# Two reorderings in the second phase of a decoder kernel: the cross product ahead of the selection on VectorE, the short spectra ahead of the turned weights on TensorE

### What is the reference?

```python
def _autocorrelation(Q, K, V):                       # Q: the tile x; K = V: the context; H = 8, L = 64
    ...
    qf = jnp.fft.fft(q, axis=2)
    kf = jnp.fft.fft(k, axis=2)
    corr = jnp.fft.ifft(qf * jnp.conj(kf), axis=2).real
    topk = int(C * np.log(L))                        # 8
    w, idx = jax.lax.top_k(corr.transpose(0, 1, 3, 2), topk)
    w = jax.nn.softmax(w, axis=-1)
    pos = jnp.arange(L)[:, None]
    out = jnp.zeros_like(v)
    for i in range(topk):
        g = jnp.minimum(idx[:, :, None, :, i] + pos, L - 1)
        out = out + w[:, :, None, :, i] * jnp.take_along_axis(v, g, axis=2)
    return out.transpose(0, 2, 1, 3).reshape(B, L, D)

x = _layernorm(x + _L0_attn_ref(x, L0_attn_w_gate, L0_attn_w_up, L0_attn_w_down), axis=-1)
x = _layernorm(x + _L0_xattn_ref(x, ctx_4096, ctx_4096), axis=-1)
x = _layernorm(x + _L0_ffn_ref(x, L0_ffn_W, L0_ffn_b, L0_ffn_A, L0_ffn_Bmat, L0_ffn_LiMEs), axis=-1)
```

### Which lines change?

On VectorE, `cross_product()` of iteration m is issued ahead of `delay_picks()` (the selection) instead of behind it. On TensorE, `spectra(m, p)` is issued ahead of `turn_weights()` instead of behind it. No operation is added, removed or resized, and all waits stay with their operations. Iteration 16 has neither the cross product nor the short spectra, and its selection stands elsewhere, so nothing moves within it.

```diff
@@ TensorE, iteration2
                 if b:
                     correlation()
+                if a:
+                    spectra(m, p)
                 if c:
                     turn_weights()
-                if a:
-                    spectra(m, p)
                 if beside:
                     beside()
@@ VectorE, iteration2
                 if d and not b:
                     split_x2()
+                if a:
+                    cross_product()
                 if b and not (isinstance(m, int) and m == NT):
                     delay_picks()
-                if a:
-                    cross_product()
                 if isinstance(m, int) and m == NT:
```

### What did one profiled run look like?

The page is one execution under the profiler, slowest core; times in us unless marked ns, Lnnn a source line. Parts: engine busy times, 40 slices in busy tenths (PEclk is TensorE's granted clock), DMA queues, the critical chain, the costliest instruction groups (busy, mean ns, idle before and its releaser), DMA issues.

```text
span 648.4 us, 10577 instructions
## 1 busy us (share of the span) xinstructions
PE 609.5 (94%) x3064; PEld 472.6 (73%) x3064; DVE 493.7 (76%) x1387; ACT 311.9 (48%) x521; POOL 223.6 (34%) x282
## 2 busy tenths in 40 slices
PE   5999899999999999999999986979999999998885
PEld 4877788888888888888888874847776777765552
DVE  5687687687687687687687688679888898888375
ACT  6855553553553553553553554445454554533235
POOL 1561111111111111111111104657778687754334
PEclk9999899999999999999999999889999999999878
DMA  9610001001001001000001006563434434230006
GB/s 360 203 47 2 16 18 33 17 18 33 16 16 32 16 16 32 16 16 32 16 16 33 1 17 197 144 166 98 124 107 116 117 102 124 79 98 1 1 1 260
DMA packets 23668, 44.72 MB, mean 69 GB/s; under 512 B 5232, under 2 KB 6128, under 8 KB 23632
## 3 DMA queue, kind: packets, MB, share of 16 engines
q1 hardware_dynamic: 23632, 44.30, 22.7%
HBM read 23.31 MB, written 4.19 MB: 42 GB/s over the span
## 4 chain that ended last, share of the span: by engine, by line
PE 82%; DVE 6%; ACT 4%; issue 3%; POOL 3%; DMA 2%; ACTq 0%; SPq 0%; DVEq 0%; POOLq 0%
PE ps L426 16%; PE ps L427 16%; PE ps L428 16%; PE ps L795 5%; PE ps L773 5%; PE ps L438 4%; PE ps L738 4%; PE ps L618 3%; PE ps L707 2%; PE ps L760 2%; PE ps L559 2%; ACT side L1440 2%; PE ps L778 2%; PE ps L747 2%; DMA cx<-ctx_in_dram 1%
## 5 line engine op out<-in xcount | busy, mean ns | idle before, releaser
L1440 ACT ACTIVATE side<-mag,search 128x1376 int8<-128x1376 f32 x64 | 92.4, 1444 | 78.4 <-DVE search L936 40.3
L1647 POOL TENSOR_TENSOR stl<-x_all,sth 128x512 fp32r<-128x512 f32 x15 | 20.2, 1346 | 171.2 <-ACT sth L1405 154.4
L426 PE MATMUL ps<-wdh,sth 128*128 128x512 f32 (+1 forms) x176 | 73.5, 418 | 1.1 <-DVE stl L1032 1.1
L427 PE MATMUL ps<-wdl,sth 128*128 128x512 f32 (+1 forms) x176 | 70.9, 403 | 0.0
L428 PE MATMUL ps<-wdh,stl 128*128 128x512 f32 (+1 forms) x176 | 70.4, 400 | 0.0
L426 PE MATMUL ps<-wgh,sth 128*128 128x512 f32 (+1 forms) x180 | 68.1, 378 | 0.0
L426 PE MATMUL ps<-wuh,xsh 128*128 128x512 f32 (+1 forms) x180 | 68.1, 378 | 0.0
L427 PE MATMUL ps<-wgl,sth 128*128 128x512 f32 (+1 forms) x180 | 66.9, 372 | 0.0
L428 PE MATMUL ps<-wuh,xsl 128*128 128x512 f32 (+1 forms) x180 | 66.7, 371 | 0.0
L428 PE MATMUL ps<-wgh,stl 128*128 128x512 f32 (+1 forms) x180 | 66.7, 371 | 0.0
L427 PE MATMUL ps<-wul,xsh 128*128 128x512 f32 (+1 forms) x180 | 66.5, 370 | 0.0
(11 more groups left out here) (223 smaller groups left out, 1494.9 us busy)
## 6 DMA issues: line engine op xcount, KB each, us to landing
vhat<-vhat SPq DMA_DIRECT2D x32, 256.0 KB, 3.7
x_all<-xT_dram SPq DMA_DIRECT2D x16, 256.0 KB, 2.7
x_all<-x_dram SPq DMA_DIRECT2D x16, 256.0 KB, 2.8
cx<-ctx_in_dram SPq DMA_DIRECT2D x16, 256.0 KB, 2.9
khat<-vhat SPq DMA_DIRECT2D x32, 128.0 KB, 2.0
khat<-vhat SPq DMA_DIRECT2D x64, 64.0 KB, 2.0
out_dram<-tout SPq DMA_DIRECT2D x16, 256.0 KB, 2.1
x_all<-w_gateT_dram SPq DMA_DIRECT2D x4, 688.0 KB, 6.0
```

The lines of the kernel that those rows point to most:

```text
L426: nc.tensor.matmul(out_ap, lhsT=a[0], rhs=b[0], start=start, stop=False)
L427: nc.tensor.matmul(out_ap, lhsT=a[0], rhs=b[1], start=False, stop=False)
L1440: nc.scalar.activation(side[:], mag[:, p], ACT.Sign, bias=thr[:], scale=-1.0, accum_out=balance[:]).then_inc(balanced, 1)
L1647: return nc.gpsimd.tensor_tensor(out_ap, raw, hi.bitcast(F32), ALU.subtract)
```

### What were the times without the change?

| | before |
|---|---|
| time, median of 3 runs | 649.94 us (648.32 to 651.14) |
| profiled execution | 650.21 us, span 648.4 us |
| TensorE busy | 609.5 us (94% of the span) |
| VectorE busy | 493.7 us (76%) |
| ScalarE busy | 311.9 us (48%) |
| GpSimd busy | 223.6 us (34%) |
| granted TensorE clock, mean | 0.978 of full speed |
| chain that ended last | TensorE 82%, VectorE 6%, ScalarE 4% |
| first phase, second phase, end | to about 435 us, to about 610 us, to 648 us |

### What was expected?

It took TensorE, almost never idle in the steady middle of the second phase, to set the end. Sum: 649.9 + 10.8 + 0.7 - 1.5 = 660.0 us, as the prediction states it; range 655.5 to 663.0 us.

### Faster or slower?

Run time went up by 1.5%.

| | before | after |
|---|---|---|
| time, median | 649.75 us (4 runs, 648.32 to 651.14) | 659.41 us (4 runs, 656.21 to 661.82) |
| ratio | | 1.0147, 95% interval 1.0124 to 1.0171 |
| profiled execution | 650.21 us, span 648.4 us | 656.21 us, span 654.4 us |
| TensorE busy | 609.5 us (94%) | 606.7 us (93%) |
| VectorE, ScalarE, GpSimd busy | 493.7, 311.9, 223.6 us | 495.4, 309.4, 221.8 us |

The kernel became 1.5% slower: 9.7 us, with an interval of 8.1 to 11.1 us. TensorE, ScalarE and GpSimd are busy for 2 to 3 us less than before and VectorE for 1.7 us more, so the added time is waiting and not work; the chain that ended last holds less of TensorE and more of the other three. The profiled execution after is the fastest of its four.

The account below looks back on a forecast made before the run.

Parts of the forecast that it names:

- the main mechanism: Second phase: spectra ahead of the turned weights delay ScalarE's copy and normalisation of x, leaving TensorE idle about 0.8 us.
- the main term: TensorE's added idle time for m = 2 to 15 in the second phase: 14 x 0.77 = 10.8 us.
- one smaller term: Correlation on TensorE: the cross product, ready some 1.9 us earlier, removes waits; 1.5 us taken off.
- no slack in ScalarE's chain, so the whole length of the short spectra, 0.77 us, is lost in each of 14 iterations: 10.8 us: TensorE waits for x, m = 3 to 15, and m = 2 through the weight spectra: 14 x 0.77 = 10.8 us.
- the earlier cross product gives back 1.5 us of the correlation's waits: Correlation's waits for the cross product, at most 5.4 us in six places, mostly partly hidden loads, go; 1.5 us taken.
- the late selection is covered by the spectra, and costs 0.7 us in iteration 16 alone: Selection 1.21 us later: 0.68 us slack plus 0.77 us of spectra cover it; only m = 16 loses, about 0.7 us.

### Why was the prediction right?

The prediction was 660.0 us, slower, for a kernel measured at 659.41 us before the experiments and 659.51 us in them (649.75 and 648.78 us without the change). The direction and the main mechanism held. The size of the main term and one smaller term did not, and they offset each other together with a cost in iteration 2 that was not in the sum. That the number came out within 0.6 us is luck.

**Main cause.** In each steady iteration of the second phase the transposes of the weights on TensorE start 0.70 us later after the correlation (2.59 us instead of 1.89), because the short spectra now stand ahead of them. ScalarE copies the turned weights first and only then normalises the tile x, which TensorE needs next. So the turn of x comes 4.65 us after the correlation instead of 4.10, TensorE idles 0.54 us in front of it, and the iteration takes 12.11 us instead of 11.56. Over iterations 3 to 15 that is 157.2 us instead of 150.5. With TensorE's half of the change alone, and with ScalarE copying a quarter of the turned weights instead of all of them, the wait fell from 0.53 to 0.21 us and the iteration from 12.10 to 11.82 us, which shows that the copy is on the path.

The prediction rests on ScalarE's program order. By the Trainium skill, page "TensorE: Matmul & The Clock Gate", section "Architectural detail: the array is 16× 32×32, not 1× 128×128", "ACT/DVE are strict FIFO", that is, ScalarE and VectorE take their instructions strictly in order. The trace after the change agrees: the shift for x was ready on GpSimd at 519.84 us, yet the normalisation started at 520.08, behind the copy that had waited for TensorE until 519.60.

**The step "no slack in ScalarE's chain, so the whole length of the short spectra, 0.77 us, is lost in each of 14 iterations: 10.8 us": mis-sized.** An iteration lost 0.53 us on average over iterations 3 to 14 (12.12 against 11.59), and the 13 iterations from 3 to 15 lost 6.7 us together. The fourteenth, iteration 2, was to lose through the weight spectra, and did not: with TensorE's half alone it took 11.68 us against 11.67. On TensorE's side there was indeed no slack: before, the turn of x started 0.05 us after the normalisation had ended (517.44 and 517.39). But two parts of the 0.77 did not arrive. TensorE's own work up to the feed-forward matmuls got 0.07 us shorter (2.95 us from the correlation instead of 3.02), so that the transposes moved by 0.70. And there was slack of about 0.15 us in front of the normalisation: before, it started 0.63 us behind the copy, right after GpSimd's last step (516.35 + 0.19 = 516.54, start 516.57); after, it started 0.48 us behind the copy. In the kernel before, two chains of nearly the same length ended at that instruction, the copy and GpSimd's shift. The change lengthened the first by 0.70 us and the second by 0.34 (its last step ends 3.54 us behind the correlation instead of 3.20), so the copy now decides alone.

**The step "the earlier cross product gives back 1.5 us of the correlation's waits": wrong.** It gave back nothing in the steady iterations. The waits read for it, 5.4 us in six places, are in four of them gaps of 0.81 us in front of the first weight load of the correlation. These gaps are still there after the change, when the cross product has been done for 2 us; the profile then names another operation of VectorE for them, or none. From the turn of x to the next correlation it is 7.46 us before and after. The matmuls paused beside one of the six loads alone, by 0.08 us, in front of iteration 16. With VectorE's half of the change alone and the selection shortened, the iteration took 11.59 us, as before the change.

**The step "the late selection is covered by the spectra, and costs 0.7 us in iteration 16 alone": right for the steady iterations and iteration 16, incomplete for iteration 2.** With TensorE's half alone the iteration took 12.10 us, with both halves 12.12, so the selection adds nothing there. The weights were ready at 518.63 for transposes that started at 518.89. In iteration 16 the turn of x comes 4.64 us behind the correlation instead of 3.97, 0.67 us later. In iteration 2 the weights on GpSimd start 1.45 and 2.59 us behind the correlation in the two profiles of the whole change, against 0.74 before. GpSimd's factor for a norm of the first phase comes behind them, VectorE waits for it, and VectorE's part of the turned weights comes behind that. So the weight spectra start at 5.66 and 6.80 us instead of 4.94. With TensorE's half alone they start at 4.96, with VectorE's half alone at 6.22: this cost belongs to the late selection. Iteration 2 took 12.25 and 14.32 us, against 11.67 before.

**What the prediction did not say.** The two halves do not add. TensorE's half alone took 656.68 us and VectorE's half alone 659.31 us, against 648.78 us before and 659.51 us with both. The turned weights start when TensorE reaches them or when the weights are ready, whichever is later. Behind the correlation, TensorE reached them at 1.89 us before and the weights were ready at 1.21. TensorE's half moves the first to 2.59, VectorE's half the second to 2.34 (the transposes start at 2.47). Each alone exposes the same chain through ScalarE, and in the steady iterations the second to come is free: they take 12.10 us with TensorE's half, 12.02 with VectorE's and 12.12 with both, against 11.59. With VectorE's half alone, and GpSimd's operation behind the selection cut from 1.27 to 0.45 us by leaving out three quarters of its columns, the steady iterations took 11.59 us again and the kernel 650.48 us against 649.80.

**The sum.** The prediction had 10.8 + 0.7 - 1.5 = 10.0 us (its terms add up to 659.9, not 660.0). The pieces that the traces show for the whole change are 6.7 us in iterations 3 to 15, 0.7 us in iteration 16 and 0.6 to 2.7 us in iteration 2: 8.0 to 10.1 us. Measured were 9.7 (8.1 to 11.1) and 10.7 us (9.2 to 12.6). How much iteration 2 costs in a typical execution is not settled. Of its 0.6 and 2.7 us, 0.7 and 1.9 are the later start of the weight spectra, and why that differs between two profiles of one kernel stays open. The rest goes with the clock: from the weight spectra to the next correlation it took 6.59 and 7.52 us, and kernels without the late selection show both values too (6.73 before, 7.53 with TensorE's half and the shorter copy).

### What carries over to other kernels?

Before moving an operation of a full engine, follow the round trip that starts at the operation it is put in front of: here the short spectra filled a trip through ScalarE where they stood, and cost 0.5 us an iteration ahead of it. Reordering moves a start to the later of its own engine's turn and its operands' arrival; list both, before and after, because a late operand and a late turn hide each other, and undoing one half of a change may bring back almost nothing. Before pricing idle time in front of a weight load, look whether the matmuls pause as well; here it was 0.08 us in one place.

### What did the runs show of the hardware that was not expected?

**The gap in front of these weight loads was not a price.** The rows of the correlation's weight loads, the first from before and the second from after the change, show the same 0.81 us under two names, though in the second the cross product had ended 2 us earlier:

```profile
548.04 1.86 PEld L738 LDWEIGHTS ps<-ic,cross 128*128 128x128 f32 x16 [0.81 <-DVE cross L1172]
```

```profile
528.41 1.86 PEld L738 LDWEIGHTS ps<-ic,cross 128*128 128x128 f32 x16 [0.81 <-DVE picked L1204]
```

**The clock fell to half after two short idle times.** At the start of the second phase TensorE idles twice within a few us. In the second profile of the whole change it idled 2.46 us up to 426.25 and 1.37 us up to 428.59. The view by stretches has, in its last column but two, the granted clock (1.00 is 2.4 GHz, 0.50 is 1.2 GHz):

```profile
424.00:426.00 2.00, 0.00 (x0) 0.00 (x0) 2.00 (x11) 0.42 (x1) 0.04 (x2) 1.00 0.49 148
426.00:428.00 2.00, 0.97 (x6) 0.55 (x6) 1.66 (x4) 1.34 (x4) 0.00 (x0) 0.81 0.54 109
428.00:430.00 2.00, 1.41 (x6) 0.89 (x6) 2.00 (x3) 0.58 (x2) 1.86 (x2) 0.50 0.32 116
```

The eight matmuls of the delayed sum then took 3.68 us, against 1.94 in a steady iteration. The kernel before has this too, with idle times of 1.75 and 1.38 us and a delayed sum of 3.30 us; in the first profile after the change, with 2.46 and 1.37 us, it took 2.74 us. Two kernels that do the same in this iteration, with idle times of 1.8 and 1.4 us each, took 3.35 and 3.68 us. So how much of the delayed sum runs at the lower clock varies from one execution to the next, and what decides it is not shown. The Trainium skill, page "TensorE: Matmul & The Clock Gate", section "What's actually happening", gives the clock these two states. The trace agrees: at a granted clock of 0.50 the matmuls took 3.68 / 1.94 = 1.9 times as long.
